# Decoder, sum with x, normalization and the last layer inside the passes of the recurrent steps

## What was changed

- The `Flow` of the five recurrent steps gets a sixth layer, the last network. Its source blocks come from a chain that follows each chunk of the fifth step at fixed distances in steps (`CHAIN`): first decoder product, relu, second decoder product, bias, sigmoid, sum with x, statistics (VectorE), inverse root by a power operation and one correction (GpSimd), scaled relu (ScalarE) into the source.
- The second decoder product and the product of the last layer have the activations as the stationary operand and the weights as the moving one, in pieces of 128 nodes, so that nodes lie on partitions; their biases are rows, spread over all partitions and added by VectorE and, for the last layer, by GpSimd into x ahead of time.
- `finish` is gone from this path: VectorE adds the last product to x, and the stores are issued by the queue that loads the counts, those of the first third during the last third.
- The `part` tiles become scratch of the stages that use them. The same functions remain in a second path for other data, which does not run here.

```diff
+CHAIN = {"hidden": 5, "decoded": 7, "relu": 8, "biased": 10, "opened": 11, "scaled": 12, "kept": 14, "bias": 17}
+STORE_AT = 15
...
-        self.part = [sb(f"part{u}", [P, nb * P]) for u, (_, nb) in enumerate(PARTS)]
+        self.root_power = sb("root_power", [P, 2])
...
+    def pieces(self, ctx):
+        return [scratch(self.nc, ctx, f"part{u}", [P, nb * P]) for u, (_, nb) in enumerate(PARTS)]
...
+class Decode:
+
+
+    first: tuple
+    second: tuple
+    next_bias: object
...
+    after: object = None
+
+
+@dataclass(frozen=True)
+class Out:
+
+
+    weight: object
+    out: object
...
             if c.layer + 1 < len(layers):
-                self.turning[c.product].append(c)
+                if c.layer < 0 or self.kinds[c.layer] != "decode":
+                    self.turning[c.product].append(c)
+                    self.products = c.made
...
             @block.sync
             def _(e):
+                stores = [0]
+                whole, rest = (final[0:FULL_P * NB, :].rearrange("(p k) f -> p (k f)", k=NB),
+                               final[FULL_P * NB:N, :].rearrange("(a k) f -> a (k f)", a=1)) if final is not None else (None, None)
+
+                def store(e, q):
+                    blocks = self.chunk_blocks(q)
+                    groups = [blocks[i:i + 1] for i in range(len(blocks))] if q == 2 else [blocks]
+                    at = sum(len(self.chunk_blocks(j)) for j in range(q))
+                    for group in groups:
+                        at += len(group)
+                        c0, c1 = group[0][0] * P, (group[-1][0] + group[-1][1]) * P
+                        e.wait_ge(s["done"], at)
+                        for p0, p1 in ((0, 112), (112, FULL_P)):
+                            e.dma_start(whole[p0:p1, c0:c1], net.xN[p0:p1, c0:c1]).then_inc(s["store"], 16)
+                            stores[0] += 1
...
+                    if final is not None and n + 1 == len(layers) and k == STORE_AT and q == 2:
+                        store(e, 0)
                 e.wait_ge(s["wide_act"], total)
                 e.wait_ge(s["wide_dve"], total)
+                if final is not None:
+                    for q in (1, 2):
+                        store(e, q)
+                    e.wait_ge(s["store"], 16 * stores[0])
...
+                    for c in self.due(g - CHAIN["scaled"], "decode"):
+                        u = c.late % 2
+                        mean, var = (mv[u][:, 0:c.blocks, i] for i in (0, 1))
+                        y, t, m = inv[u][:, 0:c.blocks], root[u][:, 0:c.blocks], off[u][:, 0:c.blocks]
+                        e.wait_ge(s["spread"], sum(d.blocks for d in self.chunks if d.layer == c.layer and d.late <= c.late))
+                        if c.late > 2:
+                            e.wait_ge(s["kept"], c.made - 2)
+                        e.tensor_scalar(t, var, LN_EPS, None, ALU.add).then_inc(ch.sem, ch.up()); e.wait_ge(ch.sem, ch.n)
+                        e.tensor_tensor(y, t, net.root_power[:, 0:c.blocks], ALU.pow).then_inc(ch.sem, ch.up()); e.wait_ge(ch.sem, ch.n)
+                        e.tensor_tensor(t, y, y, ALU.mult).then_inc(ch.sem, ch.up())
+                        e.tensor_scalar(m, var, LN_EPS, -0.5, ALU.add, ALU.mult).then_inc(ch.sem, ch.up()); e.wait_ge(ch.sem, ch.n)
+                        e.tensor_tensor(t, t, m, ALU.mult).then_inc(ch.sem, ch.up()); e.wait_ge(ch.sem, ch.n)
+                        e.tensor_scalar(t, t, 1.5, None, ALU.add).then_inc(ch.sem, ch.up()); e.wait_ge(ch.sem, ch.n)
+                        e.tensor_tensor(y, y, t, ALU.mult).then_inc(ch.sem, ch.up()); e.wait_ge(ch.sem, ch.n)
+                        e.tensor_tensor(m, mean, y, ALU.mult).then_inc(ch.sem, ch.up()); e.wait_ge(ch.sem, ch.n)
+                        e.tensor_scalar(m, m, -1.0, None, ALU.mult).then_inc(s["scaled"], 1)
+                    for c in self.due(g - CHAIN["bias"], "decode"):
+                        e.wait_ge(s["kept"], c.made)
+                        x = net.xN[:, c.cols].rearrange("p (b f) -> p b f", f=P)
+                        e.tensor_tensor(x, x, along(layers[c.layer].after.next_bias, c.blocks), ALU.add).then_inc(s["biases"], 1)
...
+                        if self.kinds[c.layer] == "out":
+                            if c.late > 1 + c.apart:
+                                e.wait_ge(s["done"], c.late - 1 - c.apart)
+                            else:
+                                e.wait_ge(s["rz"], 2 * (c.turn - 1))
+                            for b in range(c.blocks):
+                                piece = net.aggT[:, (c.first + b) * P:(c.first + b + 1) * P]
+                                ins = e.matmul(ps[:, bank, b * P:(b + 1) * P], piece, layers[c.layer].weight, start=True, stop=True)
+                            ins.then_inc(s["last"], 1)
+                        elif gated:
...
+                    for c in self.due(g - CHAIN["hidden"], "decode"):
+                        e.wait_ge(s["next"], c.turn)
+                        e.wait_ge(s["kept"], self.products)
+                        if c.late > 1:
+                            e.wait_ge(s["biased"], c.late - 1)
+                        e.matmul(ps[:, SOURCE, 0:c.size], layers[c.layer].after.first[0], net.hT[:, c.cols], start=True, stop=True)\
+                            .then_inc(s["hidden"], 1)
+                    for c in self.due(g - CHAIN["decoded"], "decode"):
+                        e.wait_ge(s["relu"], c.late)
+                        for b in range(c.blocks):
+                            ins = e.matmul(ps[:, SOURCE, PAIR + b * P:PAIR + (b + 1) * P], mid[c.late % 2][:, b * P:(b + 1) * P],
+                                           layers[c.layer].after.second[0], start=True, stop=True)
+                        ins.then_inc(s["decoded"], 1)
...
+                    for c in self.due(g - CHAIN["relu"], "decode"):
+                        e.wait_ge(s["hidden"], c.late)
+                        if c.late > 2:
+                            e.wait_ge(s["opened"], c.late - 2)
+                        e.activation(mid[c.late % 2][:, 0:c.size], ps[:, SOURCE, 0:c.size], ACT.Relu,
+                                     bias=layers[c.layer].after.first[1]).then_inc(s["relu"], 1)
+                    for c in self.due(g - CHAIN["opened"], "decode"):
+                        e.wait_ge(s["biased"], c.late)
+                        e.activation(mid[c.late % 2][:, 0:c.size], mid[c.late % 2][:, 0:c.size], ACT.Sigmoid).then_inc(s["opened"], 1)
+                    for c in self.due(g - CHAIN["kept"], "decode"):
+                        u = c.late % 2
+                        e.wait_ge(s["scaled"], c.late)
+                        for b in range(c.blocks):
+                            ins = e.activation(source(c.layer + 1, c.first + b), net.xN[:, (c.first + b) * P:(c.first + b + 1) * P],
+                                               ACT.Relu, scale=inv[u][:, b:b + 1], bias=off[u][:, b:b + 1])
+                        ins.then_inc(s["kept"], 1)
...
+                            if self.kinds[c.layer] == "gru":
+                                e.tensor_tensor(h, h, new, ALU.add).then_inc(s["next"], 1)
+                            else:
+                                e.tensor_tensor(h, h, new, ALU.add).then_inc(ch.sem, ch.up()); e.wait_ge(ch.sem, ch.n)
+                                e.tensor_scalar(h, h, 0.0, None, ALU.max).then_inc(s["next"], 1)
+                    for c in self.due(g - CHAIN["biased"], "decode"):
+                        e.wait_ge(s["decoded"], c.late)
+                        e.tensor_tensor(mid[c.late % 2][:, 0:c.size].rearrange("p (b f) -> p b f", f=P),
+                                        ps[:, SOURCE, PAIR:PAIR + c.size].rearrange("p (b f) -> p b f", f=P),
+                                        along(layers[c.layer].after.second[1], c.blocks), ALU.add).then_inc(s["biased"], 1)
+                    for c in self.due(g - CHAIN["scaled"], "decode"):
+                        u = c.late % 2
+                        e.wait_ge(s["opened"], c.late)
+                        if c.late > 2:
+                            e.wait_ge(s["scaled"], c.late - 2)
+                        e.tensor_tensor(net.xN[:, c.cols], net.xN[:, c.cols], mid[u][:, 0:c.size], ALU.add).then_inc(ch.sem, ch.up())
+                        e.wait_ge(ch.sem, ch.n)
+                        for b in range(c.blocks):
+                            e.bn_stats(stats[u][:, b, :], net.xN[:, (c.first + b) * P:(c.first + b + 1) * P]).then_inc(ch.sem, ch.up())
+                        e.wait_ge(ch.sem, ch.n)
+                        for b in range(c.blocks):
+                            e.bn_aggr(mv[u][:, b, :], stats[u][:, b, :]).then_inc(s["spread"], 1)
+                    for c in self.due(g - WIDE_SLOTS, "out"):
+                        x = net.xN[:, c.cols]
+                        e.wait_ge(s["last"], c.late)
+                        e.wait_ge(s["biases"], c.late)
```

(76 more changed lines are left out.)

7 lines of the change are left out of this document (3 added, 4 removed).

## The computation

```python
h = jnp.maximum(_layernorm(x, axis=-1), 0.0)
x = x + _L2_gnn_ref(h, edge_index, ...)
h = jnp.maximum(_layernorm(x, axis=-1), 0.0)
x = x + _L3_gnn_ref(h, edge_index, L3_gnn_W, L3_gnn_b)
...
# inside _L2_gnn_ref: encoder, then five of these steps
def step(h, w):
    m = h @ w
    agg = segment_sum(m[src], dst)
    gi = agg @ gru_wih.T + gru_bih
    gh = h @ gru_whh.T + gru_bhh
    r = sigmoid(ir + hr)
    z = sigmoid(iz + hz)
    n = jnp.tanh(i_n + r * h_n)
    return ((1.0 - z) * n + z * h, None)
h, _ = jax.lax.scan(step, h, conv_w)
h = jnp.maximum(h, 0.0)
out = jnp.maximum(h @ dec_w1.T + dec_b1, 0.0) @ dec_w2.T + dec_b2
return jax.nn.sigmoid(out)
...
# inside _L3_gnn_ref
aggregated = segment_sum(node_features[source_nodes], dest_nodes)
return aggregated @ W.T + b
```

## Where the time went without the edit

| | before |
|---|---|
| time, median of 3 (lowest, highest) | 4571.83 us (4571.43, 4576.5) |
| the profiled execution: time, span | 4574.1 us, 4569.4 us |
| mean granted clock of TensorE | 0.951 |
| TensorE busy | 3911.7 us (86%) |
| VectorE busy | 3167.0 us (69%) |
| ScalarE busy | 2555.4 us (56%) |
| GpSimd busy | 1208.2 us (26%) |

### Profiler output for the unedited kernel

How to read it: one execution, slowest core, us unless ns; L and a number is a source line. 1 busy time by engine, 2 the same in 40 slices (tenths; PEclk the granted TensorE clock), 3 DMA queues, 4 the chain that set the end, 5 groups by cost and what they waited for, 6 DMA issues and landing times. The chain is left out here.

```text
span 4569.4 us, 65414 instructions
## 1 busy us (share of the span) xinstructions
PE 3911.7 (86%) x17460; PEld 3024.7 (66%) x17462; DVE 3167.0 (69%) x5496; ACT 2555.4 (56%) x4604; POOL 1208.2 (26%) x1455
## 2 busy tenths in 40 slices
PE   0115599999999599999579999999999999994998
PEld 0104578888888444444348888888888888882787
DVE  9859957667676568776636766766866866863585
ACT  1116656656656368886345555565555565553555
POOL 0010042543534000000014244244244244230423
PEclk9997699999999799999779999999999999997898
DMA  2003454544544022221024344344344344430443
GB/s 53 0 22 151 187 163 123 139 132 125 142 129 124 0 82 79 73 76 41 0 70 125 105 122 121 104 122 121 104 122 120 106 118 121 110 82 0 144 132 107
DMA packets 225799, 456.85 MB, mean 100 GB/s; under 512 B 31624, under 2 KB 91912, under 8 KB 225375
## 3 DMA queue, kind: packets, MB, share of 16 engines
q1 hardware_dynamic: 213246, 446.17, 33.9%
q10 hardware_dynamic: 11456, 5.20, 0.6%
q0 software_dynamic: 800, 1.97, 0.2%
HBM read 409.37 MB, written 43.87 MB: 99 GB/s over the span
## 5 line engine op out<-in xcount | busy, mean ns | idle before, releaser
L1779 PE MATMUL ps<-wide,hi 128*128 128x512 f32 (+2 forms) x5733 | 2206.3, 387 | 2.2 <-ACT aggT L1843 1.2
L1779 PE MATMUL ps<-wide,lo 128*128 128x512 f32 (+2 forms) x5733 | 2153.7, 379 | 0.0
L1734 DVE CAST wide<-ring 128x1536 fp32r<-128x1536 uint8 (+2 forms) x1323 | 1383.0, 1045 | 654.5 <-PE ps L1779 647.0
L1757 POOL TENSOR_TENSOR lo<-hN,high 128x128 fp32r<-128x128 f32 x1323 | 1151.4, 870 | 2470.8 <-PE ps L1779 1348.1
L1779 PEld LDWEIGHTS ps<-wide,hi 128*128 128x128 f32 x5733 | 1079.4, 188 | 210.0 <-issue 10.6
L1779 PEld LDWEIGHTS ps<-wide,lo 128*128 128x128 f32 x5733 | 1081.1, 189 | 193.7
L1734 ACT CAST wide<-ring 128x768 fp32r<-128x768 uint8 (+1 forms) x1323 | 1193.5, 902 | 3.9 <-DMA ring<-count 2.8
L1856 ACT CAST hi<-high 128x128 fp32r<-128x128 f32 x1323 | 396.3, 300 | 1055.2 <-PE ps L1779 774.6
L1511 PE MATMUL ps<-hN,piece 128*128 128x512 f32 (+2 forms) x1274 | 519.4, 571 | 2.5 <-DVE hN L1478 2.5
L1909 DVE TENSOR_SCALAR high<-hN 128x128 int32<-128x128 int32 x1323 | 482.1, 364 | 52.9 <-ACT hN L1895 52.8
L1478 DVE TENSOR_TENSOR hN<-hN,ring 128x512 f32<-128x512 f32 (+1 forms) x637 | 410.0, 674 | 111.0 <-ACT hN L1460 73.9
(11 more groups left out here) (204 smaller groups left out, 2732.7 us busy)
## 6 DMA issues: line engine op xcount, KB each, us to landing
ring<-count SPq DMA_DIRECT2D x441, 320.0 KB, 2.9
ring<-count SPq DMA_DIRECT2D x441, 256.0 KB, 2.6
ring<-count SPq DMA_DIRECT2D x441, 224.0 KB, 2.5
count<-count_rows SPq DMA_DIRECT2D x49, 800.0 KB, 3.4
ring<-count SPq DMA_DIRECT2D x49, 416.0 KB, 3.2
ring<-count SPq DMA_DIRECT2D x49, 384.0 KB, 3.1
xN<-in_x ACTq DMA_DIRECT2D x1, 2744.0 KB
out<-xN SPq DMA_DIRECT2D x7, 392.0 KB
```

The lines of the kernel that those rows point to most:

```text
L1734: return copy(wide[:, g % WIDE_SLOTS, c0:c1].rearrange("p (t u f) -> p t u f", u=2, f=P), rows[:, g % ROW_SLOTS, c0:c1].rearrange("p (t f ...
L1757: e.tensor_tensor(lo[:, g % CUT_SLOTS, :], source(n, k), high[:, g % CUT_SLOTS, :].bitcast(F32), ALU.subtract)\
L1779: ins = e.matmul(ps[:, c, 0:size], part[:, g % CUT_SLOTS, :], wide[:, g % WIDE_SLOTS, w0:w0 + size], start=k == 0 and part is hi, stop=k = ...
```

## Timing with the edit

The edit saved 2.4% of the run time.

The changed kernel takes 4465.0 us, median, against 4572.05 us before: 0.976 of the time, 95% interval 0.9741 to 0.9779, 107 us less. One of its four runs was a slow one, 5345.29 us at a mean granted clock of 0.752 where the three others had 0.959 to 0.962; the ratio is that of the fast runs, which took 4459.7, 4464.86 and 4465.15 us.

A forecast was written before the change was run, and what follows sets the result against it. The prediction took TensorE to bound the edge sums. From 4572.05 us it took 118 us: 109 in the middle (147 - 19.1 - 22.6 + 4), plus 15 at the end, less 6 of stalls, giving 4453 us, range 4436 to 4480.

The forecast's parts named there:

- 147 us off the path: Between last recurrent step and last layer: gate products 20.3, decoder 57.1, sum and normalization 69.6 us all leave the path.
- Products that come back: In the TensorE-limited stream: gates of seven chunks 19.1 us and decoder 22.6 return; transposes and clock give back 4.
- 6 us of stalls: Allowance in the stream for GpSimd's nine small operations and 256-column addition per chunk, ahead of the next low part.
- two steps of lead: GpSimd's lead in the stream, claimed to hide most of its chain; 6 us of stalls allowed.
- 100.5 us of 117: VectorE's busy time in the last step's second third; new chunk work at 2.3 us each brings it near TensorE's.
- The end, 17 us for 32: After the last sums: separate transposes go, short products, additions and transfers stay; 15 us gained.
- 118 us forecast: Whole kernel: total gain, 109 us in the middle plus 15 at the end less 6 of stalls.
- The power operation: In GpSimd's chain, named above all for holding sums up over 5 us per chunk, some 4590 us; slower: chance 0.04.

## Review

### Why the prediction was right, and where it was off

The main cause of the gain: TensorE, which limits the edge sums (116.87 us busy of 117), stood without sums for 147.0 us between the last recurrent step and the last layer, and now goes from one to the other at once. The trace after shows no gap there (no idle time over 0.9 us); 52.1 us of products and stalls came back into the stream, and 16.3 us more went at the end. Together with 3.9 us lost upstream that is the 107.3 us of the two spans.

- **147 us off the path.** Right: nothing of the gap is left. A kernel that joined only decoder and normalization, and ran the last layer as a passage of its own, kept a gap of 66 us and took 4501 us: of the 111.2 us gained from the last step on, 71.6 remained there. They come from making decoder and normalization chains on chunks, and 17.9 of them from the shorter end that this kernel also has (14.4 us for 32.3). The other 39.6 hang on the overlap with the last layer's sums, a share that holds for this tail, in which TensorE waited 15.0 us for VectorE between decoder products.
- **Products that come back, a net 37.7 us** (19.1 us of gates, 22.6 of decoder, less 4 of transposes and clock). Right: with five of GpSimd's nine small operations left out, TensorE had no idle time over 0.9 us, and from the last step on that kernel took 686.4 us against 812.0 before, 125.6 less. The gap of 147.0 and the 16.3 at the end, less 125.6, leave 37.7 us that came back. It is the sum that is borne out; gates and decoder were not priced one by one.
- **6 us of stalls: the step that failed.** The stream grew by 52.1 us against 37.7 us of products, so 14.4 us are stalls and the half clock behind two of them. The argument was that two steps of lead hide most of GpSimd's chain. In the trace GpSimd first waits 1.17 us for VectorE's statistics, then takes 4.6 us for nine dependent operations on two columns, then 0.46 us for the low part. That is over 6 us in a third whose steps take 1.6 us each and 2.6 us more where gate products stand. TensorE's longest idle times were 2.83, 2.25 and 1.68 us there and 1.95 us in the last layer's first third; the one of 2.83 and the one of 1.95 us were followed by 3.4 us at the half clock. With the five operations left out 14.4 us went. With VectorE relieved of 10.7 us instead, 0.1 us went. So it was the piece on GpSimd, and not the load of VectorE, whose 100.5 us of 117 the prediction named first. VectorE has a part in that piece even so: the 1.17 us of waiting are for its statistics, and two of the nine operations, at 4100.27 and 4101.31, took 0.66 and 0.68 us beside its casts instead of some 0.2. No kernel was run that takes either away.
- **The chain's end counts, not only its place.** With the nine operations cut into two pieces a step apart, the time from the last step on was 6.7 us shorter, but TensorE was still idle for 7.3 us of the last third (8.1 before the cut): ScalarE, in order, waited up to 2.4 us for the last of them and delivered the high part late. Most of the 6.7 us came from elsewhere: 3.5 from the first two thirds of the last layer and 1.3 from the end.
- **The end, 17 us for 32.** Right: 16.0 us for 32.3. The additions end at 4451.87 us, and 10.2 us of issuing and landing of stores follow.
- **Nothing upstream.** The forecast had no term for it; the profiled execution lost 3.9 us before the last step, in code that did not change. At the end of the first `Flow` the granted clock was 0.58 in the window from 1497 to 1513 us, where the one before had 1.00. Of four variants of the changed kernel two had 0.95 and 0.93 there and reached the last step at 3755.9 and 3755.1 us; the two with 0.59 and 0.57 reached it at 3761.4 and 3760.6. That window is not all of it: the changed kernel lay 1.4 us behind the variant with five operations left out by 1450 us, 3.8 by 1750, 5.5 by 1990, and 6.2 at the last step. Executions of one kernel differ as much (4459.7 and 4465.15 us for the changed kernel, 4444.65 and 4451.12 for that variant), so the 3.9 us may be chance and not a cost of the change. What decides it was not tried.

That the time came out within 12 us of the forecast owes something to two large terms, 147.0 and 37.7 us, that could be read off the trace before; the terms that could not be read off, stalls and upstream, missed in the same direction. By terms: 118 us forecast, less 8.4 for larger stalls, plus 1.3 at the end, less 3.9 upstream, gives 107.0.

### What to carry to other kernels

Where one engine limits a stream, separate stages between two such streams are worth their length less the work of the limiting engine in them that comes back (here 147.0 less 37.7 us, and the stalls); cut them into chains on chunks and hang them, at fixed distances, under the stream. Then count for every in-order engine the longest piece that stands ahead of its next delivery, with its wait for its input and the delays that other engines cause, against its lead in steps; mean busy time doesn't show it: GpSimd was busy for 29% of the span and held TensorE up for 14.4 us. Tiny dependent operations are the dear ones: nine on two columns took 4.6 us, as long as some five low parts of 128 columns at their median of 0.97 us, and dropping five of them won 14.4 us.

### What the runs showed of the hardware

- **A small operation of GpSimd that starts beside VectorE's cast of 1,536 columns ends with it.** VectorE's and GpSimd's timeline after:

```profile
4238.96 0.71 POOL L1847 TENSOR_TENSOR inv<-root,root_power 128x2 f32<-128x2 f32 x1
4239.72 0.96 DVE L1787 CAST wide<-ring 128x1536 fp32r<-128x1536 uint8 x1 [0.88 <-PE ps L1879]
4239.75 0.98 POOL L1848 TENSOR_TENSOR root<-inv 128x2 f32<-128x2 f32 x1
4240.59 0.22 DVE L2053 TENSOR_SCALAR high<-hN 128x128 int32<-128x128 int32 x1
4240.81 0.19 POOL L1849 TENSOR_SCALAR off<-mv 128x2 f32<-128x2 f32 x1
4241.09 0.20 POOL L1850 TENSOR_TENSOR root<-root,off 128x2 f32<-128x2 f32 x1
```

  An operation on two columns takes 0.19 to 0.22 us here where VectorE isn't casting, and 0.98 us where it starts 0.03 us behind a cast of 0.96 us. The cast of 1,280 columns takes 1.48 us, longer than that of 1,536; beside it the low part takes 0.46 us, against a median of 0.97 us over the kernel. The Trainium skill says in "SBUF — State Buffer", section "Who interferes with whom", that VectorE in a mode with two ports and GpSimd exclude each other for a whole instruction. The trace agrees for the cast of 1,536 columns: 0.98 us beside it against 0.20 us without it. Beside the cast of 1,280 columns the low part was not held up (0.46 us).
- **The power operation is not what makes the chain long.** It takes 0.91 us in the mean of 24, and 0.59 us where it ran on one column beside the slow cast, some three times a multiplication, but it is one of nine; with it kept and five others gone the stalls went.
- **Some short idle times of TensorE were followed by the half clock, others not.** After 2.83 us (and once after 1.95 us) the clock was at its half level for 3.4 us, in which 512 columns took 0.43 us from start to start instead of 0.23. After a gap of 1.68 us, and after one of 2.25 us, it stayed full. The kernel with the chain in two pieces, whose longest idle time was 1.46 us, had none of these stretches. What decides it was not tried.
